# Depthwise band weights fetched from DRAM instead of rebuilt for each image, in a convolution kernel on one core

### Which function is being tuned?

```python
# --- layer 0 ---
x = x + _L0_conv_ref(_gn(x), L0_conv_gates)      # 4x4 convolution, its weight synthesized from gates
# --- layer 1 ---
x = x + _L1_conv_ref(_gn(x), ...)

def _L1_conv_ref(x, w_in, fft_w, w1, w3, w5, w_out):
    x = _conv(x, w_in, 0, 1)                     # 64 -> 192 channels, 1x1
    xf = jnp.fft.rfft2(patches_of_16x16(x)) * fft_w
    x = back_to_image(jnp.fft.irfft2(xf, s=(16, 16)))
    x1 = _conv(x, w1, 0, c)                      # depthwise 1x1
    x3 = _conv(x, w3, 1, c)                      # depthwise 3x3
    x5 = _conv(x, w5, 2, c)                      # depthwise 5x5
    g = jax.nn.gelu(x1, approximate=False)
    out = _conv(jnp.concatenate([g * x3, g * x5, x1], axis=1), w_out, 0, 1)
    return out
```

### What does the change do?

The band matrices are built by VectorE in the first image only. SyncE stores each to a new DRAM buffer `Cd` in that image, and loads it for every stripe of the other 15 images, 256 KB at a time, three stripes ahead, into one of four buffers instead of three. The load is the first thing that SyncE issues in a stripe. TensorE waits for the load where it waited for the build. `Y1` is laid out anew: the three thirds of the hidden channels become the outer dimension, each with its 16 tile positions, where before each tile position held all 24 groups of channels; the zeroing of its borders follows the new order. The second of the two second phases of the front in a half moves from v = 7 to v = 8 on TensorE, ScalarE and VectorE.

```diff
@@ -48,11 +48,14 @@
 SUB = 3
 UNITS = 2 * SUB
 RING = 4
+WB = 4
+BAND = P * 1024
...
 Y1G = 16 * Y1W
-Y1P = NG * Y1G + 1184
-Y1N = 16 * Y1P
+Y1P = 8 * Y1G + 1184
+Y1T = 16 * Y1P
+Y1N = KC * Y1T
...
-        cw = [sb(f"cw{b}", [P, 2, 4, 128], F16) for b in range(3)]
+        cw = [sb(f"cw{b}", [P, 2, 4, 128], F16) for b in range(WB)]
         c_in = [sem(f"tiles_in{b}") for b in range(3)]
         cwr = sem("bands_built")
+        w_out = [sem(f"bands_stored{b}") for b in range(WB)]
+        w_in = [sem(f"bands_in{b}") for b in range(WB)]
...
-                            sp.dma_start(dram(a["Y1"], (n % RING) * Y1N + k * 8 * Y1G + (2 * part + s) * Y1W + 1 + (16 * h + 8 * half + 1) * TP,
+                            sp.dma_start(dram(a["Y1"], (n % RING) * Y1N + k * Y1T + (2 * part + s) * Y1W + 1 + (16 * h + 8 * half + 1) * TP,
                                               [[4 * Y1W, 32], [Y1P, 16], [1, HALF // 2]]),
...
-                sp.dma_start(ct[G % 3][:], dram(a["Y1"], (n % RING) * Y1N + G * Y1G,
+                sp.dma_start(ct[G % 3][:], dram(a["Y1"], (n % RING) * Y1N + G // 8 * Y1T + G % 8 * Y1G,
                                                 [[Y1P, 16], [2 * Y1W, 8], [1, 2 * Y1W]])).then_inc(c_in[G % 3], 16)
...
-                sp.dma_start(yt[k][:], dram(a["Y1"], (n % RING) * Y1N + at * Y1P + k * 8 * Y1G + 1 + TP,
+                sp.dma_start(yt[k][:], dram(a["Y1"], (n % RING) * Y1N + k * Y1T + at * Y1P + 1 + TP,
                                             [[8 * Y1W, 16], [Y1W, 8], [1, 32 * TP]])).then_inc(d_in[k], 16)
+
+            def bands_store(S):
+                sp.wait_ge(cwr, S + 1)
+                sp.sem_inc(issued, 1)
+                sp.dma_start(dram(a["Cd"], S * BAND, [[1024, P], [1, 1024]]),
+                             view(cw[S % WB][:], 0, [[1, 1024]])).then_inc(w_out[S % WB], 16)
+
+            def bands_load(n, S):
+                sp.wait_ge(cv, (n * 2 * NG + S + 1 - WB) * SUB)
+                if isinstance(n, int) and n == 1:
+                    for b in range(WB):
+                        sp.wait_ge(w_out[b], 2 * NG // WB * 16 if S == WB - 2 else (2 * NG // WB - 1) * 16)
+                sp.sem_inc(issued, 1)
+                sp.dma_start(view(cw[S % WB][:], 0, [[1, 1024]]),
+                             dram(a["Cd"], S * BAND, [[1024, P], [1, 1024]])).then_inc(w_in[S % WB], 16)
...
@@ -807,6 +826,13 @@
                     fn, F = front_of(n, w)
                     for sub in range(3):
                         S = 3 * H + sub
+                        if isinstance(n, int) and n == 0:
+                            bands_store(S)
+                        ahead = S + WB - 1
+                        if ahead >= 2 * NG and after:
+                            bands_load(n + 1, ahead - 2 * NG)
+                        elif ahead < 2 * NG and not (isinstance(n, int) and n == 0):
+                            bands_load(n, ahead)
                         if S % 2 == 0:
...
@@ -978,7 +1004,7 @@
                                 gates_store(n, 3 * H - 1)
                             elif not (isinstance(n, int) and n == 0):
                                 gates_store(n - 1, 2 * NG - 1)
-                        if has_front and v in (3, 7):
+                        if has_front and v in (3, 8):
                             (evens if F else spectrum)(*((fn, F, s) if F else (fn, s)))
...
             def bands(S, use):
 
-                until(dve, cv, (use - 2) * SUB)
-                nc.vector.tensor_tensor(view(cw[S % 3][:], 0, [[128, 8], [4, 32], [1, 4]]),
+                until(dve, cv, (use + 1 - WB) * SUB)
+                until(dve, w_out[S % WB], S // WB * 16)
+                nc.vector.tensor_tensor(view(cw[S % WB][:], 0, [[128, 8], [4, 32], [1, 4]]),
                                         view(a["tabs"][:], S * 256, [[32, 8], [1, 32], [0, 4]]),
                                         view(a["cmask"][:], 0, [[0, 8], [0, 32], [1, 4]]), ALU.mult).then_inc(cwr, 1)
...
+                        if v % 3 == 1 and isinstance(n, int) and n == 0 and S + 2 < 2 * NG:
+                            bands(S + 2, S + 2)
...
                 G, S, s, b = u // UNITS, u // SUB, u // SUB % 2, u % SUB
                 if b == 0:
-                    pe.wait_ge(cwr, n * 2 * NG + S + 1)
+                    if isinstance(n, int) and n == 0:
+                        pe.wait_ge(cwr, S + 1)
+                    else:
+                        pe.wait_ge(w_in[S % WB], (n - 1) * (2 * NG // WB * 16) + (S // WB + 1) * 16)
                 until(pe, gate, n * UNITS * NG + u - 2)
                 t = 0
                 for q in range(4):
                     for wi in range(2):
-                        last = nc.tensor.matmul(dw[:, b, 0:NB], cw[S % 3][:, wi, q, :],
+                        last = nc.tensor.matmul(dw[:, b, 0:NB], cw[S % WB][:, wi, q, :],
                                                 view(ct[G % 3][:], s * Y1W + b * NB + (q // 2) * TP + q % 2, [[1, NB]]),
                                                 start=(t == 0), stop=(t == 7))
                         t += 1
...
+        a["Cd"] = nc.dram_tensor("Cd", (2 * NG * BAND,), F16, kind="Internal").ap()
```

More of the change, by code:

```diff
@@ L177, in _ @@
             sp.wait_ge(zeroed, 2)
-            rows = HID * 2 // 4
-            for par in range(RING):
+            rows = 8 * 16
+            for third in range(RING * KC):
                 for off, wide in ((0, 34), (1090, Y1W - 1090)):
-                    for q in range(4):
-                        sp.dma_start(dram(a["Y1"], par * Y1N + q * rows * Y1W + off, [[Y1P, 16], [Y1W, rows], [1, wide]]),
-                                     view(zero[:], 0, [[34, rows], [1, wide]], 16)).then_inc(zst, 16)
+                    sp.dma_start(dram(a["Y1"], third * Y1T + off, [[Y1P, 16], [Y1W, rows], [1, wide]]),
+                                 view(zero[:], 0, [[0, rows], [1, wide]], 16)).then_inc(zst, 16)
             sp.wait_ge(ev, 13)
@@ L191, in _ @@
                                  dram(a["ws"], (32 * t + 16 * u) * 1024, [[1024, 16], [1, 1024]])).then_inc(s_in, 16)
-            sp.wait_ge(zst, 128 * RING)
+            sp.wait_ge(zst, 32 * KC * RING)
         @block.gpsimd
@@ L1119, in body @@
                             weighed_low(fn, F, s)
-                        if v % 3 == 1 and (S + 2 < 2 * NG or after):
-                            bands((S + 2) % (2 * NG), n * 2 * NG + S + 2)
+                        if v % 3 == 1 and isinstance(n, int) and n == 0 and S + 2 < 2 * NG:
+                            bands(S + 2, S + 2)
                         t = STEP_AT.get((H, v))
```

### What did one profiled run look like?

The page is one execution under the profiler, slowest core; times in us unless marked ns, Lnnn a source line. Parts: engine busy times, 40 slices in busy tenths (PEclk is TensorE's granted clock), DMA queues, the critical chain, the costliest instruction groups (busy, mean ns, idle before and its releaser), DMA issues.

```text
span 9365.5 us, 192600 instructions
## 1 busy us (share of the span) xinstructions
PE 8124.1 (87%) x68304; PEld 4544.7 (49%) x68304; DVE 5244.5 (56%) x7025; ACT 3764.1 (40%) x5412; POOL 3612.4 (39%) x2637
## 2 busy tenths in 40 slices
PE   1999999999588889898989889898989889898996
PEld 1444444444455555555555555555555555555542
DVE  2222222222467676666767676666767676676752
ACT  0011101110355555555555555555555555555541
POOL 2122212221245444444444454444444444444441
PEclk5999999999799999999999999999999999999998
DMA  5454565453356899989999999999989899998998
GB/s 92 76 95 84 90 107 93 83 93 72 67 145 175 251 255 260 255 254 247 252 259 260 251 259 257 257 258 254 252 257 261 255 253 256 260 252 252 254 298 308
DMA packets 1295484, 1934.06 MB, mean 207 GB/s; under 512 B 113472, under 2 KB 901056, under 8 KB 1278080
## 3 DMA queue, kind: packets, MB, share of 16 engines
q1 hardware_dynamic: 1184000, 1488.38, 64.5%
q10 hardware_dynamic: 110592, 434.16, 14.6%
HBM read 1141.36 MB, written 780.93 MB: 205 GB/s over the span
## 4 chain that ended last, share of the span: by engine, by line
issue 37%; POOL 24%; PE 6%; DVE 3%; ACT 1%; DMA 1%; POOLq 0%; ACTq 0%; SPq 0%; DVEq 0%
POOL gs L878 14%; POOL y L873 7%; POOL xn L867 3%; PE dw L1228 3%; DMA yt<-Y 1%; DVE cw L1036 1%; PE front L1197 1%; PE pd L1247 1%; DVE fx L1075 1%; PE pd L1243 1%; DVE g L1091 1%; PE mid L1213 0%; PE front L1186 0%; DVE f L1067 0%; ACT fx L941 0%
## 5 line engine op out<-in xcount | busy, mean ns | idle before, releaser
L1228 PE MATMUL dw<-ct,cw 128*128 128x363 f16 x18432 | 3205.3, 323 | 0.0
L878 POOL TENSOR_TENSOR gs<-g,gs 128x1104 f16<-128x1104 f32 x768 | 1789.1, 2330 | 2444.1 <-ACT gs L965 2444.1
L1228 PEld LDWEIGHTS dw<-ct,cw 128*128 128x128 f16 x18432 | 1705.2, 99 | 1279.9 <-issue 393.7
L573 PE MATMUL psC<-xn,c_Wc 128*128 (+1 forms) x9216 | 2041.8, 384 | 132.5 <-DVE img L512 89.0
L573 PEld LDWEIGHTS psC<-xn,c_Wc 128*128 128x128 f16 x9216 | 902.2, 98 | 1260.6 <-issue 132.5
L965 ACT ACTIVATE gs<-g 128x1104 f16<-128x1104 f32 x768 | 861.0, 1121 | 1594.4 <-DVE g L1091 1593.3
L873 POOL TENSOR_TENSOR y<-unfolded,y 128x512 f16<-128x512 f32 x752 | 1033.1, 1396 | 1146.7 <-ACT y L953 1146.7
L959 ACT ACTIVATE g<-mid,c_w1g 128x363 f32<-128x363 f32 x2304 | 1170.7, 557 | 561.0 <-PE mid L1213 462.6
L1091 DVE TENSOR_TENSOR g<-dw,g 128x363 f32<-128x363 f32 x2304 | 1196.7, 529 | 250.4 <-PE dw L1228 152.5
L1036 DVE TENSOR_TENSOR cw<-c_tabs,c_cmask 128x1024 f16<-128x1024 f16 x768 | 1142.5, 1488 | 0.0
L512 DVE TENSOR_TENSOR img<-psC,img 128x512 f32<-128x512 f32 x256 | 176.8, 691 | 1578.4 <-PE psC L573 1302.2
(11 more groups left out here) (118 smaller groups left out, 5618.4 us busy)
## 6 DMA issues: line engine op xcount, KB each, us to landing
Gd<-gs ACTq DMA_DIRECT2D x768, 552.0 KB, 7.4
gt<-Gd SPq DMA_DIRECT2D x768, 552.0 KB, 5.9
ct<-Y SPq DMA_DIRECT2D x384, 576.0 KB, 9.5
Y<-y SPq DMA_DIRECT2D x768, 264.0 KB, 9.4
yt<-Y SPq DMA_DIRECT2D x768, 264.0 KB, 7.9
img<-in_x SPq DMA_DIRECT2D x32, 2048.0 KB, 24.2
raw<-in_x SPq DMA_DIRECT2D x64, 1024.0 KB, 18.1
xs<-img SPq DMA_DIRECT2D x128, 512.0 KB, 9.9
```

What stands on the lines that cost most here:

```text
L573: last = nc.tensor.matmul(psC[:, p, :], a["Wc"][:, wi, si * 4 + kw, :], view(xn[b][:], di * (RP + 2) * FR_W + (c * 4 + si) * FR_W + kw, [[ ...
L878: nc.gpsimd.tensor_tensor(gs[S % 3][:, 1], g[S % 2][:], gs[S % 3][:, 0], ALU.subtract).then_inc(glo, 1)
L1228: last = nc.tensor.matmul(dw[:, b, 0:NB], cw[S % 3][:, wi, q, :], view(ct[G % 3][:], s * Y1W + b * NB + (q // 2) * TP + q % 2, [[1, NB]]), ...
```

### How long did it take before?

| | |
|---|---|
| median of 3 runs | 9,414.4 us (9,407.89 to 9,423.51) |
| profiled execution, its own time | 9,367.56 us |
| span of the profile | 9,365.5 us, mean granted TensorE clock 0.954 of full speed |
| busy, share of the span | TensorE 87%, VectorE 56%, ScalarE 40%, GpSimd 39% |
| DMA | 1,934.06 MB, mean 207 GB/s |

### What was predicted before the run?

TensorE and DMA were taken as nearly level; 390 us of DMA work plus 39 us for the bands exceeds the 420 us image, so DMA binds, 10 to 20 us more over 15 images: 9,640 us, between 9,230 and 9,790.

### What happened to the run time?

The edit cost 2.6% of the run time.

The kernel after takes 9,663.53 us (9,647.1 to 9,671.29, median of 4) against 9,418.95 us before on the same chip (median of 4): 1.0257 of the time before, 95% interval 1.0237 to 1.0278, or 245 us more. Its profiled execution took 9,655.9 us, with a span of 9,653.8 us and a mean granted TensorE clock of 0.931 (0.954 before).

What follows compares the result with a forecast made beforehand.

Steps and rivals of the forecast that it cites:

- the limit passes from TensorE to the DMA engines: Steady images of the last stage: DMA work of 429 us exceeds the 420 us image, so 150 to 300 us more.
- The price of the load: Band loads, 12.6 MB an image: at queue 10's 19.9 GB/s an engine, 39 us of all 16 engines.
- The image length: Steady images of the last stage: from about 420 us to 430 to 440 us an image.
- TensorE's gain: Waits on VectorE's fx, 26 us an image: mostly removed, 13 to 20 us gained an image if DMA allows.
- The move to unit 8: Later second phases, unit 8 for 7: with the free VectorE, could remove most of 26 us of fx waits an image.
- the danger: Unfold behind unit 8: one unit less before the next expand, which already waits 20.1 us of 3,000; not priced.
- the order of Y: Layout of Y: strides change, not bytes or packets, counted nothing; shorter packets could give 9,200 us (faster 0.33).

### Why was the prediction right, and which of its terms were mis-sized?

The prediction was that the limit passes from TensorE to the DMA engines, because a load of 256 KB a stripe is put on engines that are already busy for 0.93 of the time, and that this makes the kernel slower, 9,640 us. It took 9,664 us. The direction and the mechanism are borne out; that the total came so near is partly luck, as the terms below show.

- **The main cause is the bytes of the band loads.** On the kernel before, with nothing taken away, one more load of 256 KB a stripe that nothing reads took 1.0172 of its time. The bands from DRAM without the other two parts of the change took 1.0177. With the load cut to an eighth of its bytes, and every instruction and wait kept, the whole change took 0.9964 for 1.0257, though SyncE spent as long on issuing (about 970 us of 2,000, against 980 with the full load and 740 before). In the middle of the run the DMA share is 0.95 to 0.98 in all the kernels with the full load, 0.91 to 0.93 in the kernel before and 0.89 to 0.91 with the eighth.
- **The loads share their engines with everything else.** The load is on SyncE's queue, the gate stores on ScalarE's; together the two queues take 76.0 + 19.6% of the 16 engines' time in the steady images. The Trainium skill, "DMA: Bandwidth & Descriptors", section "Issuing engines are not separate DMA queues", says that transfers run on the same 16 engines whichever engine started them; the sum, 95.6% for a DMA share of 0.96 to 0.97, is in line with that.
- **The price of the load was an estimate at the upper end.** It was put at 39 us of all 16 engines an image, from the rate of the gate stores. The shares of the queues times the span give 79.6% x 9,365.5 = 7,455 us before, 83.5% x 9,653.8 = 8,061 us after and 82.8% x 9,499.3 = 7,865 us with the bands alone: 40 and 27 us more an image (over 15 images), for the same bytes. With an eighth of the load the same sum is 7,298 us, less than before although more was moved. So a packet's time was no constant in these runs, and the sum was good for the sign and not for the last per cent.
- **The image length came out close:** 430 to 440 us were forecast, and 441 us were measured for the middle images; 150 to 300 us more in all were forecast, and 245 us were measured.
- **TensorE's gain was sized far too high.** A gain of 13 to 20 us an image was expected if DMA allowed it. TensorE's waits on fx, the values that VectorE prepares for the two transforms, did fall from 26 to 9 us an image (to 17 with the second phase left at unit 7 and the old order of Y). But with the load cut to an eighth, and the DMA share at 0.89 to 0.91, the kernel gained 0.36%, 33 us or 2 us an image. The waits on yt, the projection's operands from DRAM, had risen from 23.8 to 120.9 us of 3,000: the gain of one wait went into another. No run had the small load with unit 7, so how much of this is unit 8 is not known.
- **The move to unit 8 stood on the wrong side of the sum.** One unit more before the second of the second phases was counted with the gain, as more time for VectorE. With the second phase back at unit 7, and all else kept, the kernel took 1.0179 for 1.0257 of the time before (1.0177 for 1.0217 with the old order of Y). The sum had named the danger, that the unfold by VectorE has one unit less before the next expansion, but not priced it. TensorE's waits for the unfold, with unit 8 against unit 7, are 61 us of 3,000 against 18.
- **Nothing was counted for the order of Y, and no cost was measured:** 1.0179 with the new order and 1.0177 with the old, both with the second phase at unit 7. So the forecast total came near by luck, as two misses cancelled: the passing of the limit to DMA was forecast at 2.4% (9,640 of 9,414 us) and costs 1.8% with the second phase at unit 7, and the 0.4% to 0.8% of unit 8 was not in the sum. The split depends on what is taken away first: with unit 8 in place, seven eighths of the bytes were worth 2.9%.
- **Order against bytes.** With the band load issued last in a stripe instead of first the kernel took 1.0231, an interval that overlaps that of the whole change. The waits on yt fell from 217.5 to 77.3 us of 3,000 and 78.5 us of waits on the band load took their place.

What stays open: why waits on yt are long with only an eighth of the load and unit 8, at a DMA share below that of the kernel before. The trace shows eight stores of Y ahead of the operands in SyncE's order, in the kernel before (11.6 to 14.3 us of issuing) as with the small load (12.4 to 16.7 us). With the small load SyncE also stood still for 420 us of 3,000 at the band load until a buffer came free, and the operands behind it stood too; before, it waited for depthwise matmuls for 156 us. Whether this brings the stores too near to the operands was not tried with the small load. How unit 8 makes the wait on yt longer was not isolated either.

### What carries over to other kernels?

Before work is moved from a compute engine to transfers, add up the time of the DMA engines in the stage where it happens: here, at a share of 0.93, a tenth more of transfers cost 1.7% of the time, though no engine read what they brought. A freed engine is worth what the next limit leaves of it; here removing 1.48 us of VectorE a stripe took 9 to 12 us an image off TensorE's waits on it, and the waits on transfers rose by 23 (the bands alone, against the kernel before). Moving a step later to give one wait more room can shorten the room behind it, as the second phase at unit 8 did, so read both waits before moving it.

### What did the runs show of the hardware?

With the full load the DMA engines were busy for 0.95 to 0.98 of the time while they moved 271 to 282 GB/s (windows from 4000 to 9000 us, six kernels). This goes with the mix of transfers: in its last 365 us the kernel before moved 314 GB/s at a share of 0.92. The Trainium skill, "DMA: Bandwidth & Descriptors", section "Where 436 GB/s comes from", puts the HBM limit of a core at about 358 GB/s; in this trace the engines were nearly always busy well below that, and for this mix the measurement decides.

Issuing is not free: eight stores of 264 KB in pieces of 528 bytes kept SyncE for 11.6 to 14.3 us before and 14.2 to 17.6 us after (timelines from 5000 to 5600 us), and what stood behind them in program order waited.

A stall also cost time after it had ended. In the kernel after, the four matmuls on yt that followed the wait of 11.40 us took 1.06 us; the next four, 7.6 us later, took 0.64 us:

```profile
5230.91 0.64 PE L1273 MATMUL pd<-yt,c_W 128*64 128x512 f16 x4
```

The windows view just behind that wait (the granted clock is the third number from the right; DMA shares of such short windows can pass 1):

```profile
5223.00:5229.00 6.00, 5.73 (x47) 3.54 (x48) 0.98 (x2) 0.55 (x2) 0.00 (x0) 0.62 1.05 321
5229.00:5235.00 6.00, 6.00 (x61) 3.62 (x60) 3.05 (x5) 3.50 (x6) 2.28 (x1) 1.00 1.00 303
```

The granted clock was 0.62 in the 6 us behind the wait, a mix of the levels of 1.2 and 2.4 GHz, and 1.00 in the next 6 us. Over the steady images it fell from 0.97 or 0.98 to 0.94 or 0.95, while TensorE's busy time in the whole program rose from 8,124.1 to 8,200.1 us, 5 us an image over 15 images; how much of that is the clock was not measured.
